# The key search of a product-key memory, per graph instead of per head, with the first lookups inside it

**Profiler page.** The page is one execution under the profiler, slowest core; times in us unless marked ns, Lnnn a source line. Parts: engine busy times, 40 slices in busy tenths (PEclk is TensorE's granted clock), DMA queues, the critical chain, the costliest instruction groups (busy, mean ns, idle before and its releaser), DMA issues. The chain is left out here.

```text
span 10730.7 us, 94126 instructions
## 1 busy us (share of the span) xinstructions
PE 4997.0 (47%) x21440; PEld 3388.8 (32%) x21440; DVE 7673.0 (72%) x28299; ACT 2330.2 (22%) x4364; POOL 7804.0 (73%) x8205
## 2 busy tenths in 40 slices
PE   6434445364544535445364444535445364443306
PEld 3222233242333323333242332323333242332204
DVE  3877687777778777686776777777787776777644
ACT  2211222122222212222122221212212122221102
POOL 0677777777777777777777777777777777777774
PEclk7656666576766767666576666767667676666657
DMA  1233333333333333333333333333333333333332
GB/s 51 83 106 105 105 108 105 105 107 105 108 105 105 108 105 108 105 106 107 105 108 105 108 105 105 107 105 108 105 105 107 105 108 105 108 105 105 106 105 65
DMA packets 419702, 1105.18 MB, mean 103 GB/s; under 512 B 131897, under 2 KB 156609, under 8 KB 418754
## 3 DMA queue, kind: packets, MB, share of 16 engines
q0 software_dynamic: 393216, 1074.27, 34.8%
q1 hardware_dynamic: 25922, 24.91, 0.7%
HBM read 1094.46 MB, written 4.19 MB: 102 GB/s over the span
## 5 line engine op out<-in xcount | busy, mean ns | idle before, releaser
L1188 POOL DMA_INDIRECT ring<-in_table_dram,idx_cur x8192 | 7802.0, 952 | 2815.8 <-issue 1958.7
L1204 DVE SCALAR_TENSOR_TENSOR ps<-ring,wgt_cur,ps 128x256 f32<-128x256 f32 x7168 | 3236.3, 485 | 1970.7 <-DMA ring<-in_table_dram,idx_cur 1918.2
L305 PE MATMUL ps<-wbig,tmps 128*128 128x128 f32 (+1 forms) x8832 | 1267.2, 325 | 1030.8 <-ACT tmps L1086 805.0
L305 PEld LDWEIGHTS ps<-wbig,tmps 128*128 128x128 f32 (+1 forms) x8832 | 1206.5, 236 | 1630.9 <-ACT tmps L1086 985.9
L305 PE MATMUL ps<-xq,wbig 128*128 128x128 f32 (+1 forms) x1280 | 474.6, 544 | 1003.6 <-DVE place L1118 609.2
L471 PE MATMUL ps<-ident,xn 128*128 128x128 f32 x512 | 141.4, 431 | 1326.0 <-DVE xn L452 1326.0
L305 PE MATMUL ps<-xnT,wbig 128*128 128x512 f32 (+2 forms) x992 | 683.3, 787 | 44.8 <-ACT xnT L465 32.4
L646 ACT ACTIVATE tmps<-ps,cols 128x512 f32<-128x512 f32 x608 | 418.0, 688 | 1134.7 <-PE ps L305 1134.7
L305 PEld LDWEIGHTS ps<-xq,wbig 128*128 128x128 f32 x1280 | 276.9, 316 | 1051.2 <-DVE place L1118 613.6
L471 PEld LDWEIGHTS ps<-ident,xn 128*128 128x128 f32 x512 | 90.7, 215 | 1357.1 <-DVE xn L452 1352.8
L657 DVE SCALAR_TENSOR_TENSOR x<-ps,sml,x 128x128 f32<-128x128 f32 x1408 | 395.2, 343 | 131.6 <-PE ps L305 118.7
(11 more groups left out here) (241 smaller groups left out, 8866.1 us busy)
## 6 DMA issues: line engine op xcount, KB each, us to landing
ring<-in_table_dram,idx_cur POOLq DMA_INDIRECT x8192, 2.8
wbig<-in_wbig_dram SPq DMA_DIRECT2D x1, 10027.0 KB, 29.7
x<-in_x_dram SPq DMA_DIRECT2D x16, 256.0 KB, 3.3
adj_row<-in_adj_dram SPq DMA_DIRECT2D x16, 256.0 KB, 3.9
out_dram<-x SPq DMA_DIRECT2D x16, 256.0 KB, 2.8
wbig<-in_wbig_dram SPq DMA_DIRECT2D x1, 1793.5 KB
cols<-in_cols_dram SPq DMA_DIRECT2D x1, 202.5 KB
rows<-in_rows_dram SPq DMA_DIRECT2D x1, 2.6 KB
```

The source lines that it names most:

```text
L305: return nc.tensor.matmul(out, lhsT, rhs, start=start, stop=stop, skip_group_check=True)
L1188: pool.indirect_dma_start(ring[:, n % RING, :], None, table_d, bass.IndirectOffsetOnAxis(lookup_slot(idx_cur, t)[:, c:c + 1], 0))\
L1204: nc.vector.scalar_tensor_tensor(acc, ring[:, n % RING, :], w, acc, ALU.mult, ALU.add)\
```

**Timings so far.**

| | before |
|---|---|
| time, median of 3 runs | 10711.94 us (10711.51 to 10718.14) |
| the profiled execution: its own time | 10732.44 us |
| its span | 10730.7 us |
| POOL busy | 7804.0 us (73%) |
| DVE busy | 7673.0 us (72%) |
| PE busy, ACT busy | 4997.0 us (47%), 2330.2 us (22%) |
| DVE idle, waiting for a gathered buffer (lines 1204, 1209, 1202) | 1918.2 + 144.6 + 115.2 us |

**Task.**

```python
q = (x @ Wq_pk).reshape(b, n, P, HEADS, DIM_KEY).transpose(2, 0, 1, 3, 4)      # P=2, HEADS=8, DIM_KEY=64
sim = einsum('pbnhd,pkhd->pbnhk', q, pk_keys)                                  # 128 keys
scores, idx = top_k(sim, 16)                                                   # the search
index = idx[0][..., :, None] + 128 * idx[1][..., None, :]                      # 16 x 16 pairs
score = scores[0][..., :, None] + scores[1][..., None, :]
final_scores, pk_idx = top_k(score, 16)                                        # the lookup
k, v = weighted sums of 16 rows of keys_table and values_table per head        # 128 rows per node: gathers, sums
out = attention(q, k, v) @ Wo
```

**Patch.** The search's eight steps become (graph, half of the key) instead of (half, pair of heads): a step now covers one graph and all eight heads, so that a graph is complete after two steps. The query projection of a step is four matmuls of 128 columns in place of one of 512. In the first group (`AT_ONCE = (0, 1)`), VectorE runs the whole lookup of graph 0 directly behind its two steps, and likewise that of graph 1; ScalarE's copy of the next graph's similarities waits there until the lookup is over, since both use `simb`. The step `early` of the first group falls away. In the other groups the lookups stay where they were.

```diff
-            blk = range(8)
+            turns = [(g, p) for g in range(GRAPHS) for p in range(2)]
...
-                    mm(ps[b % 2], chunk(W("pkq"), b), xq, True, True).then_inc(Pe.sem, 1)
...
+                for n, (g, p) in enumerate(turns):
+                    if n >= 2:
+                        pe.wait_ge(A.sem, A.at(("q", *turns[n - 2])))
+                    for hp in range(4):
+                        ins = mm(chunk(banks[n % 2], hp), chunk(W("pkq"), 4 * p + hp), tok(xq, g), True, True)
+                    ins.then_inc(Pe.sem, 1)
...
+                    if p == 0 and g - 1 in at_once:
+                        t = gr.first + g - 1
+                        weights_act(act, t)
+                        act.wait_ge(lookup[t][2].sem, lookup[t][2].at("idx"))
                     for hh in range(2):
-                        act.wait_ge(Pe.sem, Pe.at(("sim", b, hh)))
-                        ins = nc.scalar.copy(simb[:, b % 2, 4 * hh:4 * hh + GRAPHS, :], v4(ps[2 + hh]))
+                        act.wait_ge(Pe.sem, Pe.at(("sim", g, p, hh)))
+                        ins = nc.scalar.copy(simb[:, n % 2, 4 * hh:4 * hh + 4, :],
+                                             banks[2 + hh].rearrange("p (u k) -> p u k", u=4))
                     ins.then_inc(A.sem, 1)
...
-                for b in range(8):
-                    p, hp = b // 4, b % 4
-                    dve.wait_ge(A.sem, A.at(("sim", b)))
-                    units = [(hh * 4 + g, g, hp * 2 + hh) for g in range(GRAPHS) for hh in range(2)]
+                for n, (g, p) in enumerate(turns):
+                    dve.wait_ge(A.sem, A.at(("sim", g, p)))
+                    units = [(hh * 4 + hp, hp * 2 + hh) for hp in range(4) for hh in range(2)]
...
                     fill(3)
-                dve.wait_ge(D.sem, D.at(("top", 7)))
+                    if p == 1:
+                        dve.wait_ge(D.sem, D.at(("top", g, p)))
+                        found(g)
...
-            out += [("early", cur, old)] if cur else [("l3experts", old)]
+            out += [("early", cur, old)] if old and cur else [("l3experts", old)] if old else []
+            out += [("early", cur, None)] if cur and mid and not old else []
...
+                    elif kind == "search" and what.number == 0:
+                        def found(g):
+                            if g in AT_ONCE:
+                                numbers_dve(dve, ch, slice(g, g + 1))
+                                lookup_dve(dve, ch, fill, what.first + g)
+                                weights_dve(dve, ch, what.first + g)
+                                looked[0] += 1
+                            elif g == GRAPHS - 1:
+                                numbers_dve(dve, ch, slice(len(AT_ONCE), GRAPHS))
+
+                        DVE_OF[0][kind](dve, ch, fill, found)
```

More of the change, by code:

```diff
@@ L30 @@
 BEFORE_EARLY = 100
+AT_ONCE = (0, 1)
 EPS = 1e-5
@@ L393, in weights_dve, with numbers_dve @@
             ch.link(nc.vector.tensor_tensor(w, w, total.unsqueeze(2).to_broadcast([P, HEADS, TOPK]), ALU.mult))
-        def numbers_dve(dve, gr):
-            Pe, A, D = lookup_numbers[gr.number]
-            g = slice(0, gr.size)
+        def numbers_dve(dve, ch, g):
             nc.vector.tensor_copy(placef[:, g, 0], place[:, g, 0])
[L400 to L405, removed]
+            ch.link(nc.vector.tensor_scalar(placef[:, g, 1], place[:, g, 1], float(NUM_KEYS), None, ALU.mult))
         def stages_of(gr):
@@ L433, in stages_of @@
                        [*LN_D, "s", "p", "x"])
-            blk = range(8)
-            PK = steps("search", [*LN_P, *[n for b in blk for n in (("q", b), ("sim", b, 0), ("sim", b, 1))]],
-                       [*LN_A, *[n for b in blk for n in (("q", b), ("sim", b))]],
-                       [*LN_D, *[("top", b) for b in blk]])
+            turns = [(g, p) for g in range(GRAPHS) for p in range(2)]
+            PK = steps("search", [*LN_P, *[n for b in turns for n in (("q", *b), ("sim", *b, 0), ("sim", *b, 1))]],
+                       [*LN_A, *[n for b in turns for n in (("q", *b), ("sim", *b))]],
+                       [*LN_D, *[("top", *b) for b in turns]])
             G3 = steps("l3gnn", [*LN_P, "agg", "h0", "h1", "y"], [*LN_A, "h0", "h1"], [*LN_D, "h", "x"])
@@ L1048, in l2gnn_dve @@
                 dve.wait_ge(D.sem, D.at("x"))
-            qpk = [tmp[0], tmp[1]]
             def search_pe(pe):
@@ L1058, in search_pe, with search_act @@
                 pe.wait_ge(A.sem, A.at("xnT"))
-                def queries(b):
-                    if b >= 2:
-                        pe.wait_ge(A.sem, A.at(("q", b - 2)))
-                    mm(ps[b % 2], chunk(W("pkq"), b), xq, True, True).then_inc(Pe.sem, 1)
-                for b in range(8):
[L1067 to L1072, removed]
+                for n, (g, p) in enumerate(turns):
[4 more added lines that the diff above has]
+                    ins.then_inc(Pe.sem, 1)
+                    pe.wait_ge(A.sem, A.at(("q", g, p)))
+                    if n >= 1:
+                        pe.wait_ge(A.sem, A.at(("sim", *turns[n - 1])))
+                    for hp in range(4):
                         for hh in range(2):
                             part = slice(hh * DK, (hh + 1) * DK)
-                            ins = mm(chunk(ps[2 + hh], g), tok(qpk[b % 2], g)[part, :],
-                                     chunk(W("keys"), b)[part, :], True, True)
-                            if g == GRAPHS - 1:
+                            ins = mm(chunk(banks[2 + hh], hp), chunk(buf[n % 2], hp)[part, :],
+                                     chunk(W("keys"), 4 * p + hp)[part, :], True, True)
+                            if hp == 3:
                                 ins.then_inc(Pe.sem, 1)
-            def search_act(act, ch):
+            def search_act(act, ch, at_once=()):
                 Pe, A, D = PK
@@ L1083, in search_act, with search_dve @@
                 xnT_act(act, PK, xq)
[L1084 to L1088, removed]
+                for n, (g, p) in enumerate(turns):
+                    act.wait_ge(Pe.sem, Pe.at(("q", g, p)))
+                    nc.scalar.copy(buf[n % 2], banks[n % 2]).then_inc(A.sem, 1)
+                    if n >= 2:
+                        act.wait_ge(D.sem, D.at(("top", *turns[n - 2])))
+                    if p == 0 and g - 1 in at_once:
+                        t = gr.first + g - 1
+                        weights_act(act, t)
+                        act.wait_ge(lookup[t][2].sem, lookup[t][2].at("idx"))
                     for hh in range(2):
-                        act.wait_ge(Pe.sem, Pe.at(("sim", b, hh)))
-                        ins = nc.scalar.copy(simb[:, b % 2, 4 * hh:4 * hh + GRAPHS, :], v4(ps[2 + hh]))
+                        act.wait_ge(Pe.sem, Pe.at(("sim", g, p, hh)))
+                        ins = nc.scalar.copy(simb[:, n % 2, 4 * hh:4 * hh + 4, :],
+                                             banks[2 + hh].rearrange("p (u k) -> p u k", u=4))
                     ins.then_inc(A.sem, 1)
-            def search_dve(dve, ch, fill):
+            def search_dve(dve, ch, fill, found=lambda g: None):
                 Pe, A, D = PK
@@ L1097, in search_dve @@
                 fill(8)
-                for b in range(8):
-                    p, hp = b // 4, b % 4
-                    dve.wait_ge(A.sem, A.at(("sim", b)))
-                    units = [(hh * 4 + g, g, hp * 2 + hh) for g in range(GRAPHS) for hh in range(2)]
-                    src = simb[:, b % 2]
-                    for u, g, h in units:
+                for n, (g, p) in enumerate(turns):
+                    dve.wait_ge(A.sem, A.at(("sim", g, p)))
+                    units = [(hh * 4 + hp, hp * 2 + hh) for hp in range(4) for hh in range(2)]
+                    src = simb[:, n % 2]
+                    for u, h in units:
                         ins = nc.vector.max(score[:, g, p, h, 0:8], src[:, u, :])
                     ch.link(ins)
-                    for u, g, h in units:
+                    for u, h in units:
                         ins = nc.vector.match_replace(simr[:, u, :], score[:, g, p, h, 0:8], src[:, u, :], LOW)
@@ L1167, in stages_of @@
             ends = dict(l0gnn=(G0[2], "x"), l0ffn=(F0[2], "x"), l1gnn=(G1[2], "x"), l1ffn=(F1[2], "x"),
-                        l2gnn=(G2[2], "x"), search=(PK[2], ("top", 7)), l3gnn=(G3[2], "x"), l3experts=(F3[2], "x"),
+                        l2gnn=(G2[2], "x"), search=(PK[2], ("top", *turns[-1])), l3gnn=(G3[2], "x"), l3experts=(F3[2], "x"),
                         adj=(G2[2], "s"))
@@ L1473, in _ @@
                         ACT_OF[what.number][kind](act)
+                    elif kind == "search" and what.number == 0:
+                        ACT_OF[0][kind](act, ch, AT_ONCE)
                     else:
@@ L1509, in _ @@
                         due[0] = max(min(due[0], what.first * PER_TILE - BEFORE_EARLY), done[0])
-                        numbers_dve(dve, what)
```

(1 more changed line is left out.)

**Predicted.** The prediction took GpSimd's stream of gathers to bound the kernel. From 10711.9 us it took 58 for the earlier start and added 7 for a stall, giving 10661 us, range 10646 to 10692.

**Effect.** The kernel needs nearly the same time, 0.4% less.

The changed kernel takes 10668.12 us, the median of six runs (10664.73 to 10676.85); the kernel before took 10712.8 us in six runs beside it (10709.05 to 10718.14). The ratio is 0.996, 95% interval 0.995 to 0.997: 45 us less.

The account below looks back on a forecast made before the run.

Parts of the forecast that it names:

- What bounds the kernel: GpSimd's stream of 8192 gathers, 1.257 us apart, hardly stalls; only its start and its stalls can move the end.
- The start: First group: two search steps instead of eight precede the first lookup, giving 262.5 us, 58 us earlier.
- That the change gains nothing beyond the start: VectorE's arithmetic stays the same, so beyond the stream's earlier start nothing is gained.
- The stall: Group 1's pass: VectorE reaches sum 256 before the first attention ends, so gathers stall 0 to 20 us, likeliest 7.
- The rest given back: The search's extra waits, from scratch shared with the lookup, cost VectorE a few us and stay behind the stream.
- The rival that ended slower: Interleaved sums and lookups delay the first attention to about 690 us; stream stands 75 us, time 10729 us; slower: 0.03.

**Why the prediction was right.**

The time was forecast at 10661 us, with a range of 10646 to 10692 us, and measured at 10668.12 us: 45 us less than before where 51 were forecast. The sum was: the stream of gathers bounds the kernel, its start moves 58 us forward, and a stall of 7 us is given back.

**What bounds the kernel: right.** The main cause of the measured outcome is that the stream of 8192 gathers on GpSimd starts earlier, less the one stall that it meets. Over the five kernels below, two of which differ from the change only in where the first two lookups stand and one only in the limit of the sums, the time follows these two numbers to within 5 us:

| kernel | first gather | longest stall | start and stall, against before | time, against before |
|---|---|---|---|---|
| before | 321.5 us | none | 0 | 0 |
| new order of the search alone | 319.8 us | none | -1.7 us | -1.5 us |
| both lookups after the second graph | 280.7 us | none | -40.8 us | -40.1 us |
| the change, profiled twice | 262.3 and 258.0 us | 19.2 and 19.3 us | -40.0 and -44.2 us | -44.7 and -42.2 us |
| the change, 30 more sums allowed | 261.2 us | none | -60.3 us | -60.0 us |

The fourth column is worked out: the first gather less 321.5, plus the stall. The fifth is the difference of the medians; the change was timed in two sets of runs, each beside the kernel before.

**The start: right.** The forecast was the first lookup's indices at 262.5 us, by two search steps of 9.76 us and a lookup of 21.2 us behind 221.8 us. They stood at 261.72 + 0.29 us, and the first gather at 262.3. In the second profile of the same kernel it started at 258.0, so that the two agree to within 1 us is chance.

**That the change gains nothing beyond the start, since VectorE's arithmetic stays the same: right.** With the first two lookups put back behind the whole search, and the new order kept in all 16 groups, the kernel took 10710.83 us, ratio 0.9999 (0.999 to 1.0008), with VectorE busy for 7671.2 us against 7673.0 before.

**The stall: the mechanism was right, the term was too small.** The forecast said that VectorE, limited to sums two tiles beyond the attentions done, would reach sum 256 at 588 us, that GpSimd would run out of buffers at 615 us, and that the first attention would end at 616 us, a stall of 0 to 20 us, likeliest 7. Its own two moments give 1 us; how the 7 was reached it does not say. Sum 256 came at 587.9 us, GpSimd issued its last free buffer at 612.65 us, and the attention ended at 630.8 us; the stall was 19.2 us. The mis-sized term is the stretch from 588 us to the attention's end, estimated at 28 us and measured at 43 us. In it VectorE was busy for 26.2 us, about what was estimated, but it also waited 15.1 us for TensorE (6.8 + 5.1 + 3.2 us) and 1.0 us for ScalarE. Before the change those waits did not exist in the like stretch of 58 us: 47 sums and the waits for their buffers filled them, 21.1 + 12.1 us, beside 24.6 us of other work. The forecast left the sums and their own waits out of the stretch and did not count what they had covered. This is read from the traces; no run isolates it. With the limit raised by 30 sums the stall was gone and the kernel took 10652.27 us against 10670.08 us for the change run beside it, 17.8 us less; that shows the price of the stall in the time. That the total came within 7 us though the stall came out 12 us larger is in part luck: the time fell by 45 us where the start and the stall of the first profile account for 40, and 19.2 us lies just inside the 0 to 20 that were allowed.

**The rest given back:** none that the change makes. The profiles of before and after also differ behind the last gather, 111.1 and 118.4 us. A second profile of the changed kernel has 111.0 us.

The rival that ended slower had the additional sums and lookups delay the first attention to 690 us and the stream stand for 75 us. The attention did end 50 us later than before (630.8 us against 581.0), but the stall was 19.2 us, a quarter of the rival's.

**What to carry to other kernels.**

Where one steady stream of issues sets the time, start it with the first piece that is complete, and order the work before it so that one piece becomes complete early; here the reordering itself, which stays off that stream, cost nothing that could be measured. A stream that starts earlier also comes sooner to the first limit behind it, such as a double buffer that frees late: follow the consumer to that limit, and cost the stretch up to its release with the waits that the filler work had hidden, not only with the busy time. Here a start 22.7 us later cost 2 us, less than the interval, and a limit 30 sums wider took 18 us more off than the change alone.

**What the runs showed of the hardware.**

**An issue is not a transfer.** A gather occupies GpSimd for 942 to 949 ns and is followed by 0.3 us in which the profile shows nothing, 1.25 us in all, while its rows land 2.8 us after the issue:

```profile
DMA to landing us min/median/max: 2.6/2.8/4.9
```

The DMA engines are busy only 37% of the time while the stream runs. The stream is thus bound by issuing, and what starts it earlier shortens the kernel by as much, less the stalls that it then meets. The Trainium skill, on its page "Perfetto Trace Analysis", section "DMA Instruction — SWDGE (GPSIMD)", says that the profiler's end of such an instruction is the end of writing its descriptors and not of moving the data; the trace agrees, with 0.95 us against 2.8 us.

**A profiled execution can stand 20 us above the median of its kernel.** The stream without its stall took 10276 us in the second profile of the changed kernel, 10275 us in the first, 10276.8 us with the new order alone, but 10298.1 us in the profile of before, 10292.8 us with 30 more sums and 10292.7 us with both lookups later. The profiled execution of before, 10732.44 us, is 20 us above the median of its kernel, that with 30 more sums, 10672.32 us, also 20 us, and that with both lookups later, 10686.57 us, 14 us: these are the three with the longer stream. So two profiles alone would have given the change 56 us (10730.7 less 10674.9); the medians give 45. The difference lies in the gathers themselves: GpSimd is busy for 7783.4 to 7784.5 us in the three shorter streams and for 7798.7 to 7804.0 us in the three longer ones. Why one gather takes some 2 ns more in some executions stays open.

**The granted clock behind the last gather is a matter of the execution.** In the 20 us that begin 20.5 us after the last gather, the granted clock was 0.63 in the first profile of the changed kernel and 0.85 in the second, at the same place of the same program (36 matmul instructions fall into it in the first, 48 in the second); 0.5 is 1.2 GHz and 1 is 2.4 GHz, so a part of that stretch ran at either level. What precedes it is nearly the same in both: 60 us without a matmul (60.05 and 60.71), then short groups of the last attention with waits between them. The columns are busy us of each engine, granted clock, DMA share and GB/s; the first profile, then the second:

```profile
10577.00:10597.00 20.00, 12.34 (x36) 7.81 (x37) 6.42 (x28) 2.55 (x5) 0.00 (x0) 0.63 0.00 0
```

```profile
10574.00:10594.00 20.00, 9.66 (x48) 6.89 (x48) 7.77 (x44) 5.93 (x9) 0.00 (x0) 0.85 0.00 0
```

The Trainium skill, on its page "TensorE: Matmul & The Clock Gate", part 1, says that the array is throttled by default, that activity releases it, and that the moment varies from run to run with the same kernel. The two profiles agree that it varies: 0.63 against 0.85, and 7 us of difference in the tail, with no difference in the program.
